# A message-passing kernel with its edge features kept feature-major in pairs of slots

## The diff under test

In the first stage h is computed only feature-major. Even and odd slots of a pair lie in the two halves of the partitions, so two matmuls of 320 columns a slot remain; the pair's h, with its bias, goes to DRAM with 640 columns a partition, in a ring of five pairs. One-hot rows, statistics and the addition of the bias are done for a pair on VectorE (two `bn_stats`, one `tensor_scalar` over 640 columns). In the second stage a pair is loaded feature-major into a ring of five. ScalarE applies batch norm's scale and shift and silu in one instruction of 128x640; five PE transposes turn the pair into rows of edges in PSUM, of which VectorE copies two tiles and ScalarE three into SBUF for the segment sum. GpSimd has no work there. The loops go by bodies of 20 slots. The general path, run only for inputs whose windows do not fit, is changed in the same way.

The diff, without most of its removed lines (they are in the kernel above):

```diff
...
     if not (isinstance(n, int) and n == 0):
         engine.wait_ge(sem, n)
+def at(k, each, offset):
+    return k * each + offset
+def wait_at(engine, sem, k, each, offset):
+    if not isinstance(k, int) or k * each + offset > 0:
+        engine.wait_ge(sem, k * each + offset)
 def loop_halves(engine, first, end, turn):
...
     PIECES = NT // PT
     CHUNKS = NT // CT
     TABLE_POOL = 3 * NODES // 4
+    BODY = 4 * S
+    BODIES = G // BODY
+    PAIRS = G // 2
     assert EDGES == G * EG and G == SB * S and SB <= P and NODES == NP * NT and NT == PIECES * PT
...
+    h_dram = nc.dram_tensor("h_scratch", (G, D, EG), fp32, kind="Internal").ap()
     x1_dram = nc.dram_tensor("x1_scratch", (NODES, D), fp32, kind="Internal").ap()
...
         window_regs = [nc.vector.alloc_register(f"window_reg{s}") for s in range(S)]
+        pair_regs = [[nc.vector.alloc_register(f"window_reg_{two}_{s}") for s in range(S)] for two in range(2)]
+        def pair_windows(dve, two):
+            return [dve.snap(reg, min_val=0, max_val=NODES - 1) for reg in pair_regs[two]]
+        def load_pair_windows(dve, i, two):
+            dve.load(pair_regs[two], base_row[0:1, ds(i, 1), 0:S].rearrange("o a q -> o (a q)"))
+            return pair_windows(dve, two)
+        def all_bodies(engine, body):
+            body(0, BODY)
+            with engine.Fori(1, BODIES) as k:
+                body(k, BODY)
+            body(BODIES, G - BODIES * BODY)
         def load_windows(dve, i):
...
             RING = 2 * S
             Z = sb(here, "Z", [P, RING, TG, 2 * D])
             ZT = sb(here, "ZT", [P, 2, EG])
-            h_ring = sb(here, "h_ring", [P, RING, TG, D])
-            spread = sb(here, "spread", [D, 2, D])
-            scale_col = sb(here, "scale_col", [P, 1])
-            shift_col = sb(here, "shift_col", [P, 1])
-            ones_f = sb(here, "ones_f", [D, P])
+            h_ring = sb(here, "h_ring", [P, 5, EG])
             stats = sb(here, "stats", [P, G * 6])
             moments = sb(here, "moments", [P, 2])
             mean = sb(here, "mean", [P, 1])
             off = sb(here, "off", [P, 1])
             var = sb(here, "var", [P, 1])
             ones_bf = sb(here, "ones_bf", [P, D], bf16)
-            hot = sb(here, "hot_a", [P, RING, TG, WIN], bf16)
+            hot = sb(here, "hot_a", [P, 5, 2, TG, WIN], bf16)
             dst_float = sem("dst_float")
             first_float = sem("first_float")
...
                 def _(sp):
...
+                    def body(k, slots):
+                        for s in range(slots):
+                            wait_at(sp, rows_done, k, BODY, s + 1 - RING)
+                            sp.dma_start(Z[:, s % RING, :, D:2 * D], edge_v[at(k, BODY, s)]).then_inc(e_loaded[s % RING], 16)
...
+                    def turn_rows(k, s):
+                        r = s % RING
+                        wait_at(pe, zt_taken, k, BODY, s - 1)
+                        pe.wait_ge(e_loaded[r], at(k, 32, 16 * (s // RING) + 16))
+                        pe.wait_ge(gathered[r], at(k, 32 * TG, 16 * TG * (s // RING) + 16 * TG))
                         for j in range(TG):
...
+                            last = nc.tensor.transpose(banks(2 * (s % 2), 2, P, EG)[:, j * P:(j + 1) * P],
                                                        Z[:, r, j, :], ident[:, :])
...
+                    def dense(k, s, alone):
+                        q, ab = s // 2, s % 2
+                        bank = 4 + 2 * (q % 2)
+                        pe.wait_ge(zt_taken, at(k, BODY, s + 1))
+                        if ab == 0:
+                            wait_at(pe, h_ready, k, 10, q - 1)
+                        for c in range(2):
+                            nc.tensor.matmul(PS[ab * D:(ab + 1) * D, bank + c, 0:HC], W1_sb[:, :],
+                                             ZT[:, s % 2, c * HC:(c + 1) * HC], start=True, stop=True)
+                        if alone:
+                            nc.tensor.matmul(PS[D:P, bank, 0:HC], W1_sb[:, :], ZT[:, s % 2, HC:2 * HC],
+                                             start=True, stop=True)
+                        if ab == 0:
+                            pe.wait_ge(hot_ready, at(k, 10, q + 1))
                         for j in range(TG):
...
+                            last = nc.tensor.matmul(PS[0:D, bank + ab, HC:HC + WIN], ones_bf[:, :],
+                                                    hot[:, q % 5, ab, j, :], start=(j == 0), stop=(j == TG - 1))
+                        last.then_inc(dense_done, 1)
+                    def body(k, slots):
+                        for s in range(slots):
+                            if not (slots < BODY and s == slots - 1):
+                                turn_rows(k, s + 1)
+                            dense(k, s, slots < BODY and s == slots - 1)
+                    turn_rows(0, 0)
+                    all_bodies(pe, body)
                     pe.wait_ge(count_added, G)
+                    pe.wait_ge(h_ready, PAIRS + 1)
                     pe.wait_ge(mean_in, 1)
                     nc.tensor.matmul(PS[:, 6, 0:1], halves[:, :], moments[:, 0:1], start=True,
...
+                    def store(k, q):
+                        act.wait_ge(h_ready, at(k, 10, q + 1))
+                        act.dma_start(h_dram[ds(at(k, BODY, 2 * q), 2)].rearrange("g f c -> (g f) c"),
+                                      h_ring[:, q % 5, :]).then_inc(h_stored[q % 5], 16)
+                    def body(k, slots):
+                        for s in range(slots):
+                            act.wait_ge(rows_done, at(k, BODY, s + 1))
+                            wait_at(act, dense_done, k, BODY, s - 1)
+                            act.activation(ZT[:, s % 2, :], banks(2 * (s % 2), 2, P, EG), ACT.Copy).then_inc(zt_taken, 1)
+                            if s % 2 == 1 and not (isinstance(k, int) and k == 0 and s == 1):
+                                store(k, s // 2 - 1)
+                    all_bodies(act, body)
+                    store(BODIES, 1)
+                    act.wait_ge(h_ready, PAIRS + 1)
+                    act.dma_start(h_dram[G - 1], h_ring[0:D, 2, :]).then_inc(h_stored[2], 16)
                     act.wait_ge(var_sb, 1)
                     act.activation(var[:, :], var[:, :], ACT.Sqrt, bias=epsP[:, :]).then_inc(root1, 1)
...
+                    for q in range(5):
+                        act.wait_ge(h_stored[q], 16 * len(range(q, PAIRS + 1, 5)))
...
+                    def one_hot(k, q, slots):
+                        wait_at(dve, dense_done, k, BODY, 2 * q + 2 - 10)
                         nc.vector.tensor_tensor(
...
+                            hot[:, q % 5, 0:slots, :, :].rearrange("p g t w -> p (g t) w"),
+                            window[:, :].unsqueeze(1).to_broadcast([P, slots * TG, WIN]),
+                            rel5[:, ds(at(k, BODY, 2 * q), slots), :].rearrange("p g t -> p (g t)").unsqueeze(2)
+                            .to_broadcast([P, slots * TG, WIN]), ALU.is_equal).then_inc(hot_ready, 1)
+                    def count(k, s, firsts):
+                        wait_at(dve, count_added, k, BODY, s)
+                        nc.vector.tensor_tensor(table[0:D, ds(firsts[s % S], WIN)], table[0:D, ds(firsts[s % S], WIN)],
+                                                PS[0:D, 4 + s % 4, HC:HC + WIN], ALU.add).then_inc(count_added, 1)
+                    def pair(k, q, firsts):
+                        bank = 4 + 2 * (q % 2)
+                        dve.wait_ge(dense_done, at(k, BODY, 2 * q + 2))
+                        for c in range(2):
+                            nc.vector.bn_stats(stats[:, ds(at(k, 120, 12 * q + 6 * c), 6)],
+                                               PS[:, bank + c, 0:HC]).then_inc(stats_done, 1)
+                        for s in (2 * q, 2 * q + 1):
+                            count(k, s, firsts[s // S])
+                        wait_at(dve, h_stored[q % 5], k, 32, 16 * (q // 5))
+                        nc.vector.tensor_scalar(h_ring[:, q % 5, :].rearrange("p (c e) -> p c e", c=2),
+                                                PS[:, bank:bank + 2, 0:HC], b1c[:, :], None,
+                                                ALU.add).then_inc(h_ready, 1)
+                    def body(k, slots):
+                        firsts = {}
+                        for q in range(slots // 2):
+                            for t in range(-(-2 * q // S), (2 * q + 1) // S + 1):
+                                firsts[t] = load_pair_windows(dve, at(k, 4, t), t % 2)
+                            one_hot(k, q + 1, 1 if slots < BODY and q + 1 == slots // 2 else 2)
+                            pair(k, q, firsts)
+                        if slots < BODY:
+                            q = slots // 2
+                            bank = 4 + 2 * (q % 2)
+                            dve.wait_ge(dense_done, G)
+                            nc.vector.bn_stats(stats[:, 6 * (G - 1):6 * G], PS[:, bank, 0:HC]).then_inc(stats_done, 1)
```

(160 more changed lines are left out.)

212 lines of the change are left out of this document (27 added, 185 removed).

## The program it belongs to

```python
def _mlp(h, W, b, gamma, beta):
    h = h @ W + b
    mu = jnp.mean(h, axis=0)
    var = jnp.var(h, axis=0)
    h = (h - mu) * jax.lax.rsqrt(var + EPS) * gamma + beta
    return h * jax.nn.sigmoid(h)

# layer 0
msg = _mlp(jnp.concatenate([x[row], edge_attr], axis=1), W1, b1, g1, be1)
sums = jax.ops.segment_sum(msg, col, num_segments=N)
cnt = jax.ops.segment_sum(jnp.ones((msg.shape[0],), msg.dtype), col, num_segments=N)
agg = sums / jnp.maximum(cnt, 1.0)[:, None]
L0 = _mlp(jnp.concatenate([x, agg], axis=1), W2, b2, g2, be2)
# layer 1
msg = jax.nn.relu(x[src] + edge_attr)
out = ((1.0 + eps) * x + jax.ops.segment_sum(msg, dst, num_segments=x.shape[0])) @ W.T + b

x = _layernorm(x + L0(x))
x = _layernorm(x + relu(out(x)))
```

## Baseline

| what | value |
|---|---|
| time, median of 3 runs | 9,062.82 us (9,062.39 to 9,066.14) |
| the profiled execution's own time | 9,065.97 us |
| its span | 9,063.9 us |
| first edge stage, gathers (by the windows) | about 20 to 3,945 us |
| second edge stage | about 3,955 to 4,813 us |
| third edge stage, gathers | about 5,000 to 9,000 us |
| busy in the whole span | PE 3,982.3, DVE 2,599.9, ACT 1,174.3, POOL 6,817.0 us |
| in 100 us of the first stage (3,700 to 3,800) | PE 60.05, DVE 22.41, ACT 11.27, POOL 75.62 us; clock 0.58 |
| in 100 us of the second stage (4,500 to 4,600) | PE 81.03, DVE 93.43, ACT 35.66, POOL 100.00 us; clock 0.57 |

### Profiler output for the unedited kernel

The page is one execution under the profiler, slowest core; times in us unless marked ns, Lnnn a source line. Parts: engine busy times, 40 slices in busy tenths (PEclk is TensorE's granted clock), DMA queues, the critical chain, the costliest instruction groups (busy, mean ns, idle before and its releaser), DMA issues. The chain is left out here.

```text
span 9063.9 us, 118665 instructions
## 1 busy us (share of the span) xinstructions
PE 3982.3 (44%) x36713; PEld 3251.9 (36%) x36713; DVE 2599.9 (29%) x6435; ACT 1174.3 (13%) x2055; POOL 6817.0 (75%) x6897
## 2 busy tenths in 40 slices
PE   5555555556555655568786122222222222222224
PEld 4444444444444444457773111111111111111112
DVE  3222222222222222259995111111111111111112
ACT  0111111111111111123336000000000000000001
POOL 7777777777777777779992777777777777777773
PEclk7555555555655555555555555555555555555555
DMA  3333333333333333334442222222222222222221
GB/s 101 78 78 78 79 79 79 78 78 79 79 78 78 78 80 78 78 89 124 123 126 61 68 52 51 52 52 52 52 51 52 52 52 52 51 52 52 52 52 36
DMA packets 882305, 638.15 MB, mean 70 GB/s; under 512 B 534579, under 2 KB 780831, under 8 KB 881496
## 3 DMA queue, kind: packets, MB, share of 16 engines
q1 hardware_dynamic: 590300, 326.49, 13.3%
q0 software_dynamic: 200416, 208.55, 12.4%
q10 hardware_dynamic: 91536, 102.58, 3.4%
HBM read 528.19 MB, written 108.90 MB: 70 GB/s over the span
## 5 line engine op out<-in xcount | busy, mean ns | idle before, releaser
L1179 POOL DMA_INDIRECT X<-x_scratch,idx_ring x3125 | 3001.1, 960 | 1025.0 <-issue 951.6
L359 POOL DMA_INDIRECT Z<-in_x_dram,src_idx x3125 | 2962.6, 948 | 971.6 <-issue 951.7
L1208 PE MATMUL PS<-hot_c,msg_c 128*64 128x48 f32 x6250 | 811.4, 310 | 3155.4 <-ACT msg_c L1194 3155.4
L1208 PEld LDWEIGHTS PS<-hot_c,msg_c 128*64 128x64 f32 x6250 | 713.4, 223 | 3253.6 <-issue 2551.3
L394 PE MATMUL PS<-ident,Z 128*128 128x128 f32 x3125 | 726.9, 389 | 1576.0 <-DMA Z<-in_x_dram,src_idx 1569.1
L394 PEld LDWEIGHTS PS<-ident,Z 128*128 128x128 f32 x3125 | 509.7, 197 | 1671.5 <-issue 1347.6
L538 DVE BATCH_NORM_STATS2 stats<-PS 128x320 f32 (+1 forms) x625 | 311.8, 499 | 2661.6 <-PE PS L415 2648.2
L466 ACT ACTIVATE ZT<-PS 128x640 f32<-128x640 f32 x625 | 440.0, 704 | 3477.5 <-PE PS L394 3477.5
L628 POOL TENSOR_TENSOR normed<-normed,shift 128x320 f32<-128x320 f32 x625 | 823.0, 1355 | 37.3 <-DVE normed L675 37.3
L423 PE MATMUL PS<-W_sb,ZT 128*64 128x64 f32 x12500 | 843.0, 309 | 0.0
L1231 DVE TENSOR_TENSOR E<-X,E 128x320 f32<-128x320 f32 x625 | 318.0, 509 | 1779.8 <-DMA X<-x_scratch,idx_ring 1779.8
(11 more groups left out here) (139 smaller groups left out, 2520.2 us busy)
## 6 DMA issues: line engine op xcount, KB each, us to landing
Z<-in_edge_attr_dram SPq DMA_DIRECT2D x625, 160.0 KB
h_scratch<-h_ring ACTq DMA_DIRECT2D x625, 160.0 KB, 1.9
h_turns<-h_scratch SPq DMA_DIRECT2D x125, 800.0 KB
E<-in_edge_attr_dram SPq DMA_DIRECT2D x625, 160.0 KB
Z<-in_x_dram,src_idx POOLq DMA_INDIRECT x3125
X<-x_scratch,idx_ring POOLq DMA_INDIRECT x3125, 2.4
x_nodes<-in_x_dram SPq DMA_DIRECT2D x1, 3125.0 KB
x_ring<-in_x_dram SPq DMA_DIRECT2D x25, 125.0 KB
```

Source lines behind the costliest of these rows:

```text
L359: nc.gpsimd.indirect_dma_start(out=Z[:, r, j, 0:D], out_offset=None, in_=x, in_offset=bass.IndirectOffsetOnAxis(ap=src_idx[:, n:n + 1], ax ...
L1179: nc.gpsimd.indirect_dma_start(out=X[:, s, j, :], out_offset=None, in_=x1_dram, in_offset=bass.IndirectOffsetOnAxis(ap=idx_ring[:, s, j:j ...
L1208: last = nc.tensor.matmul(PS[D:P, s % 2, 0:WIN], msg[:, s, j, :], hot[:, s, j, :], start=(j == 0), stop=(j == TG - 1))
```

## A guess before measuring

GpSimd's shift bound the second edge stage, gathers the first. Without the shift, 313 pairs at 2.3 us make 720 us in place of 858, about 140 us gained, later stages unchanged: 8,925 us, range 8,820 to 9,060 us.

## On the chip

The edit saved 1.7% of the run time.

The changed kernel took 8,911.10 us (median of 8; 8,901.19 to 8,919.82) where the kernel before, beside it, took 9,065.68 us (9,062.39 to 9,073.76): ratio 0.9829, 95% interval 0.9818 to 0.9839, 154.6 us less. The profiled execution has a span of 8,899.1 us in place of 9,063.9 us.

| part of the span | before | after | difference |
|---|---|---|---|
| start to `bn_aggr` (first edge stage) | 3,952.6 | 3,987.8 | +35.3 |
| `bn_aggr` to the DMA of the counts (second edge stage) | 858.0 | 662.4 | -195.6 |
| from there to the end | 4,253.3 | 4,248.9 | -4.4 |

The account below looks back on a forecast made before the run.

Parts of the forecast that it names:

- That the first stage stays as it is: First edge stage: bound by 3,125 gather issues, 3,934 us; dropping edge-major matmuls and joining pairs on VectorE worth about nothing.
- The second stage at 2.3 us a pair, a mixture of clocks: Second edge stage: 2.3 us taken between 2.0 and 2.83 us; 313 pairs make 720 us in place of 858.
- What a pair cost before, and the ends of the stage: Second edge stage before the change: GpSimd's additions of 1.356 us put a pair at 2 x 1.356 = 2.71 us.
- TensorE's price: Second edge stage, a pair's 20 matmul instructions and five transposes: 2.83 us at the half clock, 1.7 us at the full.
- That VectorE bounds at the full clock: Second edge stage: VectorE needs about 2.0 us a pair with register loads, TensorE at full clock 1.7 us, below it.
- ScalarE, put at about 1.2 us: Second edge stage: ScalarE's work on a pair, put at about 1.2 us.
- That a backlog of TensorE brings the full clock: Second edge stage: with a backlog TensorE is busy without pause, and the full clock is granted most of the time.
- The way to the other side: Second edge stage: clock stays at 1.2 GHz, TensorE binds at about 3.0 us a pair, kernel 9,140 us; slower 0.11.

## Looking back

### Why the prediction was right, and which of its terms were not

The forecast was 8,925 us, faster by about 140 us, and the kernel took 8,911.1 us, faster by 154.6 us. The sign and the reason were right: GpSimd's addition of the batch norm's shift bound the second edge stage, and the stage fell from 858.0 to 662.4 us when ScalarE took over the batch norm, in one instruction with silu, and TensorE's transposes turned the result. That is the main cause of the outcome. In the kernel before, with GpSimd's addition alone left out, the stage took 723.4 us, 134.6 of the 195.6 us, and the kernel 128 us less; that run computes something else, so it shows what the addition cost, and not that the new layout was not needed. That the total was close is partly luck: the pairs of slots were priced 90 us too long (720 us where they took 630.1), and against that stood 32 us at the two ends of the stage that had no term and 35 us that the first stage lost.

- **That the first stage stays as it is: wrong by 35 us.** The forecast held that stage to be bound by the gathers, issued one behind the other by GpSimd, and took joining slots into pairs on VectorE to change nothing there. The stage grew from 3,952.6 to 3,987.8 us, and the 3,125 gathers in it from 2,962.6 to 2,998.1 us. With the one-hot rows of that stage left out they took 2,957.4 us, and the kernel 30 to 37 us less. A gather that begins while VectorE makes one-hot rows is held up until that instruction ends: 1.127 against 0.945 us on average. The change made that instruction longer (a median of 0.646 in place of 0.398 us), and more of the gathers met it: 221 in place of 83. Made in two halves again, with 229 gathers still meeting one, it gave back 10 us, a quarter of the 41 us that leaving it out gave. The Trainium skill says in "SBUF — State Buffer", "SBUF: two separate sides", that VectorE and GpSimd share a pair of ports, which an instruction of VectorE with two inputs in SBUF, or one of GpSimd that reads SBUF, holds until it ends. The traces agree in one direction: the one-hot has both inputs in SBUF, the gather reads its indices from SBUF and waits, and the instructions of VectorE that read PSUM held up nothing (0.945 to 0.946 us). In the other direction they show nothing of it: the one-hots that began while a gather ran took 0.647 us, as the others did.
- **The second stage at 2.3 us a pair, a mixture of clocks: 1.99 us.** This is the mis-sized term on the other side. It was taken between 2.0 us, said to be VectorE's, and 2.83 us, TensorE's at 1.2 GHz. TensorE stood at the full clock from about 4,036 us to the end of the stage, and was busy for all of that time.
- **What a pair cost before, and the ends of the stage.** The forecast put a pair at 2 x 1.356 = 2.71 us, from the mean length of GpSimd's additions. Their records overlap: from the first to the last it was 823.0 us, 2.63 us a pair. It then compared the whole stage of 858 us with 720 us for the pairs alone. The stage has 35 us around them in the kernel before and 32 us in the changed one (`bn_aggr` alone takes 17 us), which the forecast put at nothing.
- **TensorE's price was read too low at both clocks.** The forecast took rates from windows of 1 us, 12 instructions in one at the half clock, and 15 in 0.83 us at the full one. A window counts also those that only reach into it, and a matmul record lasts about 300 ns. In the timeline of the kernel before 50 weight loads of the segment sums take 5.41 us at the half clock, 9.2 per us, and the next five slots begin 6.58 us later:

```profile
4781.99 5.41 PEld L656 LDWEIGHTS PS<-hot,msg 128*64 128x64 f32 x50 [1.18 <-issue]
...
4788.57 5.41 PEld L656 LDWEIGHTS PS<-hot,msg 128*64 128x64 f32 x50 [1.18 <-issue]
```

  Measured, the 20 instructions of a pair take 2.30 us at the half and 1.29 us at the full clock (forecast: 1.67 and 1.11 us), the five transposes 1.26 and 0.70 us (1.16 and 0.6 us): 3.56 and 1.99 us a pair in place of 2.83 and 1.7 us.
- **That VectorE bounds at the full clock: not so, by a hair.** TensorE was busy for 100% and VectorE for 75% of the time. With three transposes of five left out a pair took 1.89 us and TensorE waited for VectorE; VectorE's own waits between its additions (0.22 us a pair) belonged in its sum, and its one-hot no longer took 0.966 us once GpSimd was still, but 0.658 us. ScalarE, put at about 1.2 us without a working, took 1.40 us a pair (0.911 and 0.490 us), which bound nothing.
- **That a backlog of TensorE brings the full clock: the clock was as forecast, the reason is not shown.** With a wait put in ahead of every pair's transposes TensorE was busy for 73% of the time only, and the clock still stood at 1.00 from 4,101 us to the stage's end, through 286 pauses of 0.59 to 1.25 us; the kernel took 253 us more, by the pauses. The kernel before had it busy for 81% at a clock of 0.57. So the share of busy time does not explain which level it gets. The single pauses come nearer to it. In the second stage of the kernel before the clock rose 39 times and fell again each time behind a pause of 1.04 to 1.88 us; with GpSimd's addition left out it fell behind pauses of 1.62 to 1.95 us, and with the added wait once, behind one of 1.49 us. Every rise in these three stages came out of work without a pause. But pauses between 1.04 and 1.25 us stand on both sides, what TensorE does differs too (transposes among the segment sums), and no run took these apart. The Trainium skill, "TensorE: Matmul & The Clock Gate", "What's actually happening", says that the half clock is the default and that activity releases it; the rise in the middle of unbroken work at about 4,036 us agrees with that.
- **The way to the other side** was priced at 9,140 us, 77 us above the kernel before, for a clock that stays at 1.2 GHz. By the pair of 3.56 us it would have been, as an estimate, 313 x (3.56 - 1.99) = 491 us above the measured 8,911 us, about 9,400 us. So the chance of 0.11 for a slower kernel stood for a loss over four times as large as said, about 335 us.

### What to carry to other kernels

When work is taken from the engine that bounds a stage, price the next engines at both clocks from bursts in the timeline, not from counts in short windows. Expect instructions of VectorE that read both inputs from SBUF to get shorter when GpSimd falls still (966 to 658 ns here). Compare a stage with a stage, with its ends, and not with the sum of its turns. A stage bound by GpSimd's gathers is not out of reach of VectorE: here the one-hots, which read both inputs from SBUF, lengthened it, by their length and by how many gathers began while one ran. Before rewriting the layout, leave the bounding operation out once: here that run alone showed two thirds of the gain.

### What the runs showed of the hardware that was not expected

- A gather issued by GpSimd while VectorE made one-hot rows waited for their end: 1.07 us with 0.2 to 0.3 us of them left, 1.37 us with 0.5 to 0.6 us left, 0.945 us otherwise.
- TensorE worked without pause from about 4,016 to 4,036 us at the half clock before the full one was granted; in the repeated run of the same kernel it was granted from about 4,022 us. That is most of the difference between the two second stages, 662.4 and 654.9 us.
- With a pause added to every pair (0.59 to 1.25 us every 2.78 us) the clock did not fall from 4,101 us to the end of the stage; before that it had risen at 4,053 us and fallen at 4,066 us, behind a pause of 1.49 us.
- From 1.2 to 2.4 GHz a pair got 1.79 times as fast (3.56 to 1.99 us).
- The gathers of the third edge stage, the same code in all kernels, took 958, 975 and 988 ns on average in the three sets of runs, while those of the first stage took 959 and 960 ns in the same kernel.
